# C broadcast ahead of the low projection, a decay between low and x, and shifted operand addresses in a selective-scan kernel

**Profiler page.** How to read it: one execution, slowest core, us unless ns; L and a number is a source line. 1 busy time by engine, 2 the same in 40 slices (tenths; PEclk the granted TensorE clock), 3 DMA queues, 4 the chain that set the end, 5 groups by cost and what they waited for, 6 DMA issues and landing times. The chain is left out here.

```text
span 12383.9 us, 147114 instructions
## 1 busy us (share of the span) xinstructions
PE 11364.8 (92%) x31734; PEld 5714.7 (46%) x31734; DVE 11090.1 (90%) x11556; ACT 8440.0 (68%) x16133; POOL 9696.4 (78%) x3157
## 2 busy tenths in 40 slices
PE   7999999999999999989999999999999999976899
PEld 3444444444444444444444444444444444444577
DVE  5999999999999999989999999999999999964433
ACT  6777777777777777767777777777777777731232
POOL 5888989999888889988888889898888889830000
PEclk9999999999999999999999999999999999987899
DMA  2111111111111111111111111111111111110000
GB/s 59 47 47 45 49 53 51 47 51 54 45 48 45 55 50 50 48 50 49 48 45 47 53 51 49 50 55 47 47 46 47 55 51 51 48 34 0 4 8 10
DMA packets 427594, 553.53 MB, mean 45 GB/s; under 512 B 87456, under 2 KB 407888, under 8 KB 426720
## 3 DMA queue, kind: packets, MB, share of 16 engines
q1 hardware_dynamic: 426720, 544.23, 14.7%
HBM read 493.68 MB, written 50.38 MB: 44 GB/s over the span
## 5 line engine op out<-in xcount | busy, mean ns | idle before, releaser
L569 POOL TENSOR_TENSOR dbx<-du,b_wide 128x1536 f32<-128x1536 f32 x2048 | 7043.9, 3452 | 840.0 <-DVE hs L1038 838.2
L1038 DVE TENSOR_TENSOR_SCAN hs<-a_bank,dbx 128x384 f32<-128x384 f32 (+1 forms) x7936 | 6967.6, 938 | 271.3 <-ACT a_bank L925 248.2
L925 ACT ACTIVATE a_bank<-delta,decay 128x384 f32<-128x384 f32 x7936 | 4487.7, 582 | 2326.8 <-DVE hs L1038 2288.3
L611 PE MATMUL y_bank<-hc,ident 128*128 128x512 f32 x12288 | 5629.9, 594 | 14.3 <-DVE hc L984 14.3
L984 DVE TENSOR_TENSOR hc<-hs,c_bank 128x1536 f32<-128x1536 f32 x1920 | 3324.1, 1731 | 113.3 <-PE c_bank L601 113.0
L611 PEld LDWEIGHTS y_bank<-hc,ident 128*128 128x128 f32 x12288 | 2293.9, 191 | 2337.8 <-issue 2264.0
L631 PE MATMUL prep_bank<-X,w_in 128*128 128x384 f32 x4144 | 1485.0, 491 | 29.4 <-DMA w_low<-in_L_conv_x_proj 14.7
L667 PE MATMUL prep_bank<-xin,tap_diag 128*128 128x384 f32 x3120 | 1130.5, 498 | 208.5 <-ACT prep_bank L816 190.8
L631 PEld LDWEIGHTS prep_bank<-X,w_in 128*128 128x128 f32 x4144 | 771.3, 191 | 755.9 <-issue 239.8
L667 PEld LDWEIGHTS prep_bank<-xin,tap_diag 128*128 128x128 f32 x3120 | 560.5, 189 | 869.1 <-ACT prep_bank L816 309.7
L525 POOL TENSOR_TENSOR tmp<-tmp,du 128x1536 f32<-128x1536 f32 x258 | 891.6, 3456 | 8.6 <-ACT du L852 6.9
(11 more groups left out here) (166 smaller groups left out, 10176.5 us busy)
## 6 DMA issues: line engine op xcount, KB each, us to landing
b_wide<-bc_scratch SPq DMA_DIRECT2D x2052, 192.0 KB, 2.9
c_wide<-bc_scratch SPq DMA_DIRECT2D x128, 192.0 KB, 3.6
fwd_scratch<-fo SPq DMA_DIRECT2D x64, 384.0 KB, 2.5
fwd_in<-fwd_scratch SPq DMA_DIRECT2D x64, 384.0 KB, 3.4
res_scratch<-fo SPq DMA_DIRECT2D x32, 384.0 KB, 2.9
res_in<-res_scratch SPq DMA_DIRECT2D x32, 384.0 KB, 4.1
w_in<-in_L_conv_in_proj SPq DMA_DIRECT2D x9, 1024.0 KB, 5.5
bc_scratch<-low SPq DMA_DIRECT2D x129, 48.0 KB, 2.6
```

The source lines that it names most:

```text
L569: nc.gpsimd.tensor_tensor(dbx_buffer(cur, s)[:, :, 1:], du[:, cur.half], wide(b_wide[:, s % SLOTS, :]), ALU.mult).then_inc(dbx_ready.sem, 1)
L611: last = nc.tensor.matmul(y_bank[:, c:c + 512], ident[:, :], flat[:, c:c + 512], start=False, stop=(s == DS - 1), skip_group_check=True)
L925: return nc.scalar.activation(decay_bank(n)[:, 1:1 + HALF], delta[:, ch.half, c, :], ACT.Exp, scale=decay[:, ch.back, c, s:s + 1])
L1038: nc.vector.tensor_tensor_scan(hs[:, s % 2, c, first:], decay_bank(n)[:, first:1 + HALF], dbx_buffer(cur, s)[:, c, first:], 0.0, ALU.mult, ...
```

**Old kernel.**

- median of 3 runs: 12389.95 us (12389.69 to 12390.61)
- profiled execution: its own time: 12385.74 us
- its span in the trace: 12383.9 us
- TensorE, matmul: 11364.8 us busy (92%)
- VectorE: 11090.1 us busy (90%)
- POOL: 9696.4 us busy (78%)
- ScalarE: 8440.0 us busy (68%)

**Reference program.**

```python
def _selective_scan(xc, delta, Bm, Cm, A, Dpar):
    def step(h, t):
        d_t, B_t, C_t, x_t = t
        dA = jnp.exp(d_t[..., None] * A)
        h = dA * h + (d_t * x_t)[..., None] * B_t[:, None, :]
        y = jnp.einsum('bds,bs->bd', h, C_t)
        return (h, y)
    ...
    return jnp.swapaxes(ys, 0, 1) + xc * Dpar

def _mamba_dir(x, ip, cw, cb, xp, dw, db, alog, dpar, op):
    xin, z = jnp.split(x @ ip, 2, axis=-1)
    conv = ...                                  # depthwise over 4 steps
    xc = jax.nn.silu(jnp.swapaxes(conv, 1, 2) + cb)
    dt, Bm, Cm = ...                            # xc @ xp, cut into 16, 16 and 16 columns
    delta = jax.nn.softplus(dt @ dw + db)
    A = -jnp.exp(alog)
    y = _selective_scan(xc, delta, Bm, Cm, A, dpar)
    return y * jax.nn.silu(z) @ op
```

**Modification.** In state 2 (POOL_C + 1) TensorE broadcasts C ahead of the low projection instead of behind it. In state 3 ScalarE copies the low projection behind its first decay as before, but the x copy now follows the second decay (c == 1) instead of standing ahead of the low copies. In memory, xc, tmp, b_wide, fwd_in and res_in start 2 elements (8 bytes) later in allocations of their own length plus 2, and the blocks of hs lie 388 elements apart instead of 385.

```diff
--- before.py
+++ after.py
@@ -28,6 +28,8 @@
 STAGES = 4
 
 SLOTS = 4
+APART = 2
+HS_PITCH = 388
 PARTS = (64, 0, 32)
 DT0 = 96
 NLOW = DT0 + DTR
@@ -48,7 +50,8 @@
 ACT_U, ACT_W, ACT_LN, ACT_V = 6, 7, 8, 9
 ACT_OUT = {6: 0, 7: 1}
 ACT_SQUARE, ACT_RSTD, ACT_AFFINE = 8, 10, 13
-ACT_X = {3: (0,), 9: (1, 2), 10: (3,)}
+ACT_X_LATE = 3
+ACT_X = {ACT_X_LATE: (0,), 9: (1, 2), 10: (3,)}
 ACT_SEED = {10: 0, 11: 1, 12: 2, 13: 3}
 ACT_CONV = {11: 0, 12: 1, 13: 2, 14: 3}
 ACT_HALO = 14
@@ -163,6 +166,14 @@
         def sb(name, shape, dt=F32):
             return ctx.enter_context(nc.sbuf_tensor(name, shape, dt))
 
+        def sb_apart(name, *dims):
+            size = 1
+            for d in dims:
+                size *= d
+            flat = sb(name, [P, APART + size])[:, APART:]
+            return flat.rearrange("p (a n) -> p a n", a=dims[0]) if len(dims) == 2 else \
+                flat.rearrange("p (a b n) -> p a b n", a=dims[0], b=dims[1])
+
         def sem(name, per, ahead=4):
             s = Sem(ctx.enter_context(nc.semaphore(name)), per, ahead)
             all_sems.append(s)
@@ -189,24 +200,24 @@
 
         xin = sb("xin", [P, MC, DCONV - 1 + HALF])
         halo = sb("halo", [P, 2, MC, DCONV - 1])
-        xc = sb("xc", [P, 2, MC, HALF])
+        xc = sb_apart("xc", 2, MC, HALF)
         sz = sb("sz", [P, 2, MC, HALF])
         delta = sb("delta", [P, 2, MC, HALF])
         du = sb("du", [P, 2, MC, HALF])
-        tmp = sb("tmp", [P, MC, HALF])
+        tmp = sb_apart("tmp", MC, HALF)
         low = sb("low", [NLOW, HALF])
         bc_low, dt_low = low[PARTS[0]:PARTS[0] + 2 * DS], low[DT0:]
         rest = slice(0, PARTS[2] + 2 * DS)
         bc_parts = sb("bc_parts", [NLOW, 2, HALF], BF16)
-        b_wide = sb("b_wide", [P, SLOTS, HALF])
+        b_wide = sb_apart("b_wide", SLOTS, HALF)
         c_wide = sb("c_wide", [P, HALF])
         dbx = sb("dbx", [P, 3, MC, 1 + HALF])
-        hs = sb("hs", [P, 2, MC, 1 + HALF])
+        hs = sb("hs", [P, 2, MC, HS_PITCH])[:, :, :, 0:1 + HALF]
         hc = sb("hc", [P, 2, MC, HALF])
         carry = sb("carry", [P, DS, MC])
         fo = sb("fo", [P, KC, HALF])
-        fwd_in = sb("fwd_in", [P, KC, HALF])
-        res_in = sb("res_in", [P, KC, HALF])
+        fwd_in = sb_apart("fwd_in", KC, HALF)
+        res_in = sb_apart("res_in", KC, HALF)
         sq = fwd_in
         rstd = fwd_in[:, 0, :]
 
@@ -742,10 +753,13 @@
 
             def round_(cur, nxt, nn, prv):
                 for s in range(DS):
+                    if s == POOL_C + 1:
+                        widen_c(cur, s)
                     beside(s, cur, nxt, nn, prv)
                     if s == PE_SKIP:
                         begin_y(cur)
-                    widen_c(cur, s)
+                    if s != POOL_C + 1:
+                        widen_c(cur, s)
                     if s == PE_X_BEHIND_C:
                         convolve(s, nn, nxt, prv)
                     if s > 0:
@@ -949,7 +963,8 @@
                                 make_decay(nxt)
                             if s == ACT_SILU:
                                 silu(nxt, cur)
-                            take_x(s, nn)
+                            if s != ACT_X_LATE:
+                                take_x(s, nn)
                             if prv is not None:
                                 close(s, prv)
                             seed(s, nn, prv)
@@ -957,6 +972,8 @@
                             if s == DS - 1:
                                 for m in (0, 1):
                                     read_z(nxt, m)
+                        if c == 1 and s == ACT_X_LATE:
+                            take_x(s, nn)
                         if c == (3 if s == ACT_SILU else 2):
                             if s > 0:
                                 save_carry(cur, s - 1)
```

**Predicted.** VectorE was taken to set the pace in the scan stage, with TensorE's sequence up to the next C broadcast limiting the gain to 0.69 us a round. 128 x 0.69 = 88 us off 12390 gave 12300 us, range 12215 to 12375.

**After the run.** The edit saved 1.0% of the run time.

| | before | after |
|---|---|---|
| median | 12389.82 us (4 runs) | 12267.30 us (4 runs, 12250.44 to 12272.75) |
| ratio, 95% interval | | 0.9899 (0.9882 to 0.9916) |
| span of the profiled execution | 12383.9 us | 12266.0 us |
| VectorE busy | 11090.1 us | 11094.8 us |
| POOL busy | 9696.4 us | 8335.6 us |

The account below looks back on a forecast made before the run.

Parts of the forecast that it names:

- What bounded the gain: TensorE's sequence up to the next C broadcast only swaps places, so the product of state 3 starts 0.69 us earlier.
- forecast 1.3: Scan of state 3: its decay no longer stands behind the x copy, so it could start 1.3 us earlier.
- the wait for C in state 2: The product of state 2 waits 1.54 us for its C broadcast behind the low projection; with C ahead this goes.
- The sum: Whole kernel: 128 rounds at 0.69 us take 88 us off 12390, leaving about 12300 us.
- the term of the prediction: Scan stage: the next product starts 0.69 us earlier in each of 128 rounds, 88 us in all.
- its round: The scan-stage round read from the timeline; one round takes about 84.3 us, and 128 run.
- a faster POOL moves nothing: POOL's products already wait 840 us for the scans; made faster, they would only wait longer.
- The way to slower: Shifted hs adds 35 ns to each of 1920 VectorE products, TensorE's limit eats the rest: 12457 us; slower 0.08.
- slack: If TensorE's sequence up to the next C broadcast has hidden room, 1.3 us a round give 12220 us.

**Why the prediction was right, and where its terms were not.**

Times "after the gate" count from the start of VectorE's product of y with silu(z) in state 1, once in each of the 128 rounds. A round of the lower clock is one in which TensorE's first matmuls behind the gate ran partly at 1.2 GHz.

**The main cause is the place of the x copy.** ScalarE made the second decay of state 3 behind a copy of x, and that copy waited for TensorE (3.69 us in a round of the trace before); VectorE's scan of state 3 then waited 1.12 us for the decay. With the x copy moved behind that decay, and nothing else changed, the kernel took 12275.9 instead of 12385.2 us (0.9911, interval 0.9894 to 0.9927), which is nearly all of the whole change's 0.9899. The gains don't simply add up: the shifted addresses alone gave 23 us, and the four runs of the whole change lie 22 us apart, so the 9 us between it and the x copy alone aren't resolved.

**What bounded the gain was forecast in its place and size.** The scan of state 3 came 1.52 us earlier (forecast 1.3), but the next product needs a C broadcast that TensorE issues behind all its other work since the gate, and swapping parts of that work did not move it: it stands 17.00 us after the gate, 16.99 before. The forecast was 0.69 us a round; the product of state 3 moved from 18.22 to 17.55 us after the gate in the rounds of the lower clock and from 16.55 to 15.88 in the others, 0.67 us in both.

**C first was counted as part of the mechanism and is worth nothing by itself.** The prediction took the wait for C in state 2 out first and the decay second. That wait stood in the lower-clock rounds alone; in the others the product of state 2 had its C in time. C first alone took 12384.4 us against 12385.2 (0.9999, interval 0.9990 to 1.0009): the product of state 2 no longer waited, and the scan behind it waited 2.78 instead of 1.12 us for its decay. With the x copy moved and C left behind the low projection, the product of state 2 still waited 1.52 us, and the product of state 3 started at the same 17.55 us. Here a wait ahead of another one on the same engine cost nothing, as the second ended later anyway.

**The sum was 88 us, the runs gave 122.5 us: terms were missing.** The time fell inside the range by the range's width and not by the sum: two gains were left out, and a smaller loss. By the spans of the two traces (12383.9 and 12266.0 us, 117.9 us apart), the terms are these:

- 126 rounds at 0.67 us, 84 us: the term of the prediction.
- 18 fewer rounds of the lower clock in these two traces, 18 x 1.67 = 30 us. The prediction took its round as the pattern of all; the trace before holds two kinds, 74 rounds with the product of state 3 at 18.22 us and 52 at or near 16.55 us. In a lower-clock round the first 12 matmuls behind the gate took up to 4.52 instead of 2.85 us, with a granted clock of 0.79 instead of 1.00 over 8 us. TensorE had been idle for 2.23 us ahead of them in most rounds of both kinds, so this idle time alone does not decide between them. The Trainium skill, page "TensorE: Matmul & The Clock Gate", section "What's actually happening", says that "the default state is throttled, and activity releases the throttle"; the lower clock behind idle time, with the full clock back while the matmuls ran, agrees with it. The page also says there that the number of slow matmuls differs between runs of one kernel; the four runs of the changed kernel are in keeping with it, as far as their mean granted clock shows: 12272.75 us at 0.978, two at 0.979, 12250.44 us at 0.980.
- The lead-in, 8 us: the first gate came at 222.18 instead of 230.33 us. The prediction had written that a faster POOL moves nothing. Inside an ordinary round that held: the product of state 3 stayed in its place. For the whole kernel it did not: the shifted addresses alone took 12362.1 against 12385.2 us (0.9981, interval 0.9971 to 0.9990). In their trace the lead-in is 7.4 us shorter and the rounds that lead from one stage or layer into the next are 9.5 us shorter in sum. That POOL's faster sums and products ahead of the first scan (2905 instead of 3452 ns) shorten the lead-in was read from the traces; part of it may be chance, as one trace with the old addresses had its first gate at 225.95 us.
- The passage between the layers, 5 us (112.95 to 108.10 us), and the tail behind the last gate, 1.7 us. (Between the first gate and the last lie 10728 of the 12384 us before, so the scan stage is some 87% of the span; the tail is another 1426 us.)
- Taken off again: some 14 us in the forward stages, 64 rounds of about 0.22 us. There the part of the round behind the product of state 3 grew from 65.86 to 66.08 us (66.08 with the x copy moved alone too, 65.84 with the addresses alone); the step from the product of state 6 to that of state 7 takes 5.26 instead of 5.06 us, and ScalarE's copy of the output projection now waits for TensorE (23.7 us in 72 waits between 2000 and 9000 us), which it did not before. That this wait causes the step was read from the trace and not tried.

These sum to 115 us; the remaining 3 us were not taken apart.

**The way to slower did not come.** The prediction feared that other addresses of hs would slow VectorE's products by 35 ns, a figure for which it gave no row; they took 1729 ns on average, 1731 before. POOL's C product did get slower, 3489 instead of 3170 ns, and holds up a scan by up to 0.3 us in nearly every round; the product of state 3 starts at 17.55 and 15.88 us after the gate both with the old addresses (x copy moved alone) and with the new ones, so it cost nothing there.

**TensorE's work ahead of that C broadcast has no slack that a swap alone sets free.** The prediction left open that it had, and that a round then gains 1.3 us. With C ahead of the step matmuls in state 3, the product of state 3 started 0.7 us earlier, and the time stayed (12270.5 us): ScalarE copies the step matmuls ahead of the next decay, and the scan behind waited 0.62 us for it. Moving half of those copies behind that decay gave nothing by itself either (12270.4 us). Both together gave 12233.6 us.

**What stays open:** why fewer rounds fall to the lower clock once the rounds are shorter. With C first alone 74 of 126 rounds did, with the addresses alone 72, with the x copy alone 51, with the whole change 56. Before the change 56 of them lay in the backward stages, whose rounds are 1.4 us longer. The idle time ahead of them is 2.23 us in most rounds of every kind. No run took that idle time away.

**What to carry to other kernels.**

Where one engine waits twice in a row, find which of its suppliers ends last behind both waits: taking the first wait away alone gives nothing, and taking the second away may make the first one harmless. On an engine that runs in order, look at what stands ahead of the instruction that others need, above all a copy that itself waits; and before pricing a swap on a full engine, find the next thing that this engine owes, for its end does not move by swapping. Before a gain is multiplied by the number of rounds, check whether all rounds are of one kind.

**What the runs showed of the hardware.**

POOL's time for a product of two f32 operands changed with where they lie: 3452 ns for 1536 columns with both arrays in their old places, 2905 ns with one of them starting 8 bytes later in its allocation. In the window of 2000 to 9000 us the sums of 768 columns show it inside one kernel: fo with fwd_in, which was shifted, fell from 1822 to 1547 ns, while fo with X, neither of which has the 8 bytes, went from 1823 to 1808 ns. The product of hs and c_wide got slower, 3489 instead of 3170 ns, in the kernels in which the four blocks of hs lie 388 instead of 385 elements apart. VectorE's product of hs and C didn't change with it (1731 and 1729 ns). The shifts and the distance of the blocks were not tried apart.

TensorE's idle time of about 2.23 us at the start of each round is followed by the lower clock (a granted clock of 0.50) in some rounds and not in others. Each time the product of state 3 comes 1.67 us later, before the change and after it.
